# The head of a fused Mamba and mixture-of-experts kernel: where the second unit is normalised, who makes the first relus, and how the first quad's du is spread

## The diff under test

ScalarE normalises the second unit in two parts, one behind each of the first two silus. VectorE makes the two first relus, the second unit's h and a copy of B in SBUF. The first quad's du is spread by TensorE from SBUF into PSUM banks 5, 6 and 7, and VectorE multiplies it from there with the copy of B; the transfers that spread it by tile are gone, the stores of du stay. The second half's delta and du are made between the first scans. The second unit's convolution waits for the first inflows, and the idle matmuls ahead of the first step are 14 in place of 10. Declarations of semaphores are left out of the diff.

```diff
@@ -58,7 +58,7 @@
 
 FILLS = fill_order()
 KEPT_BUSY = {3: (4, "dt1", 1), 15: (3, "out", -1), 19: (6, "u1", 2), 23: (3, "z0", 2), 26: (4, "xn", -1), 28: (4, "xn", -1)}
-DRAINED_BY_DVE = {(w, u) for w in ("logits", "ranks") for u in range(UNITS)} | {("out", UNITS - 1)} | {("T", 1), ("u0", 1)}
+DRAINED_BY_DVE = {(w, u) for w in ("logits", "ranks") for u in range(UNITS)} | {("out", UNITS - 1)} | {("T", 1), ("u0", 1), ("dt0", 0), ("dt1", 0)}
 
 
 def fill_of(u, what):
@@ -241,6 +241,8 @@
 
         bank = [ctx.enter_context(nc.psum_tensor(f"bank{i}", [P, 512], F32)) for i in range(8)]
         dbank, Brep, ybank, fbank = bank[0:4], bank[4], bank[5], bank[6:8]
+        first_b = square[:].rearrange("p t d -> p (t d)")
+        first_du_bank = (bank[5], bank[6], bank[7], bank[5])
         xT_bank, h_bank, o_bank = bank[0:2], bank[2:4], bank[5:7]
 
 
@@ -399,11 +402,6 @@
                 sp.dma_start(du_d[0, 0].rearrange("m c (j t) -> j (m c) t", j=4)[j], du[32 * j:32 * j + 32, 0, :])\
                     .then_inc(s_duw0[j], 16)
 
-            def spread_first_du(j):
-                sp.wait_ge(s_duw0[j], 16)
-                sp.dma_start(flow[0][:, j, :], du_d[0, 0, 0, :, T * j:T * j + T].unsqueeze(0).broadcast_to([N, CH, T]))\
-                    .then_inc(s_dul0[j], 16)
-
             load_x(0)
             few = nc.allow_non_contiguous_dma(reason="a few hundred elements")
             few.__enter__()
@@ -425,8 +423,6 @@
             load_x(3)
             for j in ORDER[0:4:2]:
                 store_first_half(j)
-            for j in ORDER:
-                spread_first_du(j)
             spread_du(1)
             store_second_half()
             spread_du(2)
@@ -833,6 +829,18 @@
                     ins = nc.tensor.matmul(dbank[2 * odd + i][:], sel[rows, odd, q % 4, :], delta[u % 2][rows, q // 4, :])
                 ins.then_inc(s_dr, 1)
 
+            def spread_first_du(k):
+                i, odd = k % 2, k // 2
+                rows = slice(64 * i, 64 * i + 64)
+                pe.wait_ge(s_du, 1)
+                if k == 1:
+                    drained(pe, fill_of(0, "c"))
+                if k == 2:
+                    drained(pe, fill_of(1, "T"))
+                if k == 3:
+                    pe.wait_ge(s_bu0, 1)
+                nc.tensor.matmul(first_du_bank[k][:], sel[rows, odd, 0, :], du[rows, 0, :]).then_inc(s_dul0, 1)
+
             def add_states(Q):
                 u, q = Q // QUADS, Q % QUADS
                 pe.wait_ge(s_hc, 2 * Q + 2)
@@ -902,6 +910,9 @@
                 for g in range(STEPS):
                     if g % 2 == 0:
                         spread_pair((STEPS * j + g) // 2)
+                    if j == 0 and g in (0, 2):
+                        spread_first_du(g)
+                        spread_first_du(g + 1)
                     if g >= 11 and g % 4 == 3:
                         add_states(QUADS * j + (g - 11) // 4)
                     if g in (3, 7) and j >= 1:
@@ -956,8 +967,10 @@
 
             def first_host(g):
                 if g == 2:
+                    pe.wait_ge(s_bu0, 2)
                     conv_u(1, 0, (0, 1, 2, 3))
                 if g == 3:
+                    pe.wait_ge(s_bu0, 3)
                     conv_u(1, 1, (0, 1, 2, 3))
                 if g == 4:
                     proj_z(1, 0)
@@ -1006,7 +1019,7 @@
             spread_b(0)
             spread_c(0)
             xhat_T(1)
-            idle(10)
+            idle(14)
             for j in range(UNITS):
                 host(j)
             last = UNITS - 1
@@ -1063,13 +1076,14 @@
                 act.wait_ge(s_ff, f + 1)
                 return fbank[f % 2]
 
-            def xhats(u):
+            def xhats(u, ts=range(TT)):
                 act.wait_ge(s_frs, 4 * u + 4)
                 after(act, s_ff, fill_of(u - 1, "T") + 1 if u else 0)
-                for t in range(TT):
+                for t in ts:
                     ins = nc.scalar.activation(xhat[:, t, :], xin[u % 4][:, t, :], ACT.Identity, bias=nmr[:, t:t + 1],
                                                scale=rstd[:, t:t + 1])
-                ins.then_inc(s_xh, 1)
+                if TT - 1 in ts:
+                    ins.then_inc(s_xh, 1)
 
             def h_evac(u):
                 o = filled(u, "T")
@@ -1092,6 +1106,7 @@
                 for h in range(HALVES):
                     o = filled(0, ("u0", "u1")[h])
                     nc.scalar.activation(uc[0][:, h, :], o[:], ACT.Silu, bias=cb[:, h:h + 1]).then_inc(s_fd, 1)
+                    xhats(1, ((0, 1), (2, 3))[h])
                 act.wait_ge(s_z0, 1)
                 nc.scalar.activation(sz[0][:, 0, :], dbank[0][:], ACT.Silu)
 
@@ -1133,6 +1148,7 @@
             def one_plus(u):
                 act.wait_ge(s_e, u + 2)
                 if u == 1:
+                    act.wait_ge(s_dul0, 4)
                     for j in range(4):
                         act.wait_ge(s_duw0[j], 16)
                 after(act, s_duw[(u - 1) % 2], 64 * ((u - 1) // 2 + 1))
@@ -1160,8 +1176,6 @@
                     nc.scalar.activation(rest[:, h, :], rest[:, h, :], ACT.Exp, scale=-1.0).then_inc(s_e, 1)
                     act.wait_ge(s_e, h + 1)
                     nc.scalar.activation(minus_w[:, h, :], rest[:, h, :], ACT.Copy, bias=-1.0, scale=-1.0).then_inc(s_1pe0, 1)
-                    nc.scalar.activation(relu[:, h, :], o[:], ACT.Relu, bias=dtb[:, h:h + 1]).then_inc(s_fd, 1)
-                xhats(1)
                 act.wait_ge(s_pe, 7)
                 nc.scalar.activation(aexp[:], aexp[:], ACT.Exp).then_inc(s_aexp, 1)
                 for h in range(HALVES):
@@ -1400,30 +1414,48 @@
             nc.vector.tensor_copy(woutT[:].rearrange("p h c -> p (h c)"), bank[2][:, 0:256]).then_inc(s_pe, 1)
             nc.vector.tensor_copy(aexp[:], bank[3][:, 0:32]).then_inc(s_pe, 1)
             nc.vector.tensor_copy(b1T[:], bank[3][:, 32:64]).then_inc(s_pe, 1)
-            dve.wait_ge(s_aexp, 1)
-            nc.vector.tensor_scalar(negA[:], aexp[:], -1.0, None, ALU.mult).then_inc(s_negA, 1)
-
-            def add_log(u):
-                dve.wait_ge(s_ln, u)
-                nc.vector.scalar_tensor_tensor(delta[u % 2][:], minus_w[:], 1.0, delta[u % 2][:], ALU.add, ALU.add)\
-                    .then_inc(s_bend, 1)
-
-            def first_delta():
-                for h in range(HALVES):
-                    d = delta[0][:, h, :]
-                    dve.wait_ge(s_ln0, h + 1)
-                    nc.vector.scalar_tensor_tensor(d, minus_w[:, h, :], 1.0, d, ALU.add, ALU.add).then_inc(s_bend0, 1)
-                    dve.wait_ge(s_bend0, h + 1)
-                    dve.wait_ge(s_rl, 1)
-                    nc.vector.scalar_tensor_tensor(d, d, 0.0, relu[:, h, :], ALU.min, ALU.add).then_inc(s_dl, 1)
-                    dve.wait_ge(s_dl, h + 1)
-                    nc.vector.tensor_tensor(du[:, h, :], d, uc[0][:, h, :], ALU.mult).then_inc(s_du, 1)
+
+            def first_relu(h):
+                f = fill_of(0, ("dt0", "dt1")[h])
+                dve.wait_ge(s_ff, f + 1)
+                dve.wait_ge(s_abs, h + 1)
+                nc.vector.tensor_scalar(relu[:, h, :], fbank[f % 2][:], dtb[:, h:h + 1], 0.0, ALU.add, ALU.max)\
+                    .then_inc(s_fv, 1)
 
             def second_h():
                 f = fill_of(1, "T")
                 dve.wait_ge(s_ff, f + 1)
                 nc.vector.tensor_scalar(hT[1][:, TAPS - 1:], fbank[f % 2][:], gam[:], bet[:], ALU.mult, ALU.add)\
                     .then_inc(s_fv, 1)
+
+            dve.wait_ge(s_wb, 32)
+            for h in range(HALVES):
+                first_relu(h)
+            second_h()
+            dve.wait_ge(s_br, 1)
+            nc.vector.tensor_copy(first_b, Brep[:]).then_inc(s_fb, 1)
+            dve.wait_ge(s_aexp, 1)
+            nc.vector.tensor_scalar(negA[:], aexp[:], -1.0, None, ALU.mult).then_inc(s_negA, 1)
+
+            def add_log(u):
+                dve.wait_ge(s_ln, u)
+                nc.vector.scalar_tensor_tensor(delta[u % 2][:], minus_w[:], 1.0, delta[u % 2][:], ALU.add, ALU.add)\
+                    .then_inc(s_bend, 1)
+
+            def first_log(h):
+                d = delta[0][:, h, :]
+                dve.wait_ge(s_ln0, h + 1)
+                nc.vector.scalar_tensor_tensor(d, minus_w[:, h, :], 1.0, d, ALU.add, ALU.add).then_inc(s_bend0, 1)
+
+            def first_delta(h):
+                d = delta[0][:, h, :]
+                dve.wait_ge(s_bend0, h + 1)
+                dve.wait_ge(s_rl, 1)
+                nc.vector.scalar_tensor_tensor(d, d, 0.0, relu[:, h, :], ALU.min, ALU.add).then_inc(s_dl, 1)
+
+            def first_du(h):
+                dve.wait_ge(s_dl, h + 1)
+                nc.vector.tensor_tensor(du[:, h, :], delta[0][:, h, :], uc[0][:, h, :], ALU.mult).then_inc(s_du, 1)
 
             def second_u():
                 f = fill_of(1, "u0")
@@ -1438,12 +1470,23 @@
                 nc.vector.tensor_tensor(flow[Q % 3][:], flow[Q % 3][:], Brep[:].unsqueeze(1).broadcast_to([P, 4, T]),
```

(43 more changed lines are left out.)

## What the kernel has to compute

```python
h = (x - mu) / jnp.sqrt(var + EPS) * ln_gamma + ln_beta
u, z = jnp.split(jnp.einsum('bld,ed->bel', h, in_proj_w), 2, axis=1)
uc = _silu(causal_conv4(u, conv_w) + conv_b[None, :, None])
dt, Bm, Cm = jnp.split(jnp.einsum('bdl,ed->ble', uc, x_proj_w), [64, 80], axis=-1)
delta = softplus(jnp.einsum('blr,dr->bdl', dt, dt_proj_w) + dt_proj_b[None, :, None])
# state = exp(delta * A) * state + delta * uc * B ; y = sum over states of state * C
y = (ys + uc * D[None, :, None]) * _silu(z)
x = layernorm(x + y @ out_proj_w.T + x)
out = layernorm(x + x + topk_experts(x))      # gelu MLPs 128 -> 512 -> 128, K = 2 of E = 8
```

## The kernel as it stood

| | before |
|---|---|
| median of 3 runs | 772.81 us (769.42 to 773.18) |
| the profiled execution, its time | 773.31 us |
| its span in the trace | 771.4 us |
| busy share: VectorE, TensorE, GpSimd, ScalarE | 86%, 81%, 75%, 58% |
| VectorE busy in 37 to 60 us | 19.87 of 23.00 us |
| TensorE's granted clock in 37 to 60 us | 0.85 |
| VectorE busy in 60 to 116 us | 53.19 of 56.00 us |

### Profiler output for the unedited kernel

One profiled execution on the slowest core, in us unless ns is written; L12 is line 12 of the kernel. 1 busy time (PEld: TensorE's weight loads), 2 busy tenths in 40 slices (PEclk: granted clock), 3 DMA queues, 4 the chain that ended last, 5 costly groups with the idle time before them and its releaser, 6 DMA issues. The chain is left out here.

```text
span 771.4 us, 12172 instructions
## 1 busy us (share of the span) xinstructions
PE 623.9 (81%) x3197; PEld 304.9 (40%) x3216; DVE 660.0 (86%) x1283; ACT 448.6 (58%) x956; POOL 575.4 (75%) x546
## 2 busy tenths in 40 slices
PE   8768888987987887998798786676578999999920
PEld 4222223322332322332232231122143999999910
DVE  4289999999999999899998999999923788887855
ACT  2858487678566685757767665244310555555525
POOL 4445787986999899799989989887964456665634
PEclk9889999999998999899999978777679999999965
DMA  3095386567759658575674954966003687777754
GB/s 95 14 231 134 86 190 150 137 157 172 168 131 273 147 127 192 116 172 131 149 157 99 214 126 111 216 142 140 21 28 110 176 222 213 202 208 201 182 178 167
DMA packets 51171, 117.37 MB, mean 152 GB/s; under 512 B 8816, under 2 KB 25008, under 8 KB 43040
## 3 DMA queue, kind: packets, MB, share of 16 engines
q1 hardware_dynamic: 45344, 107.20, 57.0%
q0 software_dynamic: 4320, 8.99, 3.7%
q10 hardware_dynamic: 1440, 0.40, 0.2%
HBM read 100.21 MB, written 16.35 MB: 151 GB/s over the span
## 5 line engine op out<-in xcount | busy, mean ns | idle before, releaser
L564 POOL TENSOR_TENSOR hc<-hs,Crep 128x1024 f32<-128x1024 f32 x128 | 300.5, 2358 | 68.5 <-DVE hs L1455 51.4
L1455 DVE TENSOR_TENSOR_SCAN hs<-bank,state,flow 128x512 f32<-128x512 f32 x256 | 311.8, 1267 | 17.6 <-ACT bank L1175 7.0
L1175 ACT ACTIVATE bank<-bank,negA 128x512 f32<-128x512 f32 x256 | 164.4, 659 | 164.4 <-PE bank L833 155.6
L833 PE MATMUL bank<-delta,sel 64*128 64x512 f32 x512 | 161.1, 709 | 79.0 <-DVE hs L1455 78.7
L1438 DVE TENSOR_TENSOR flow<-flow,bank 128x2048 f32<-128x2048 f32 x63 | 142.8, 2267 | 0.6 <-DMA flow<-du_d 0.4
L1339 ACT ACTIVATE flow<-bank,b1T 128x128 f32<-128x128 f32 x284 | 81.0, 368 | 75.9 <-PE bank L1034 43.1
L833 PEld LDWEIGHTS bank<-delta,sel 64*128 64x128 f32 x512 | 42.5, 202 | 173.5 <-DVE hs L1455 134.1
L708 POOL DMA_INDIRECT results<-flow,idn x71 | 69.9, 984 | 33.0 <-issue 31.2
L842 PE MATMUL bank<-hc,kc 128*32 128x512 f32 x512 | 76.3, 671 | 8.2 <-POOL hc L564 8.2
L1042 PE MATMUL bank<-w_sb,flow 128*128 x568 | 75.5, 276 | 1.8 <-issue 1.4
L1034 PE MATMUL bank<-flow 128*128 128x128 f32 x568 | 75.7, 276 | 0.9 <-DVE flow L1613 0.5
(11 more groups left out here) (214 smaller groups left out, 866.8 us busy)
## 6 DMA issues: line engine op xcount, KB each, us to landing
flow<-du_d SPq DMA_DIRECT2D x63, 1024.0 KB
flow<-L_ffn_W SPq DMA_DIRECT2D x71, 256.0 KB
xg<-xs SPq DMA_DIRECT2D x71, 66.0 KB
du_d<-du SPq DMA_DIRECT2D x28, 128.0 KB
xin<-L_attn_x SPq DMA_DIRECT2D x8, 256.0 KB, 3.3
hs<-results SPq DMA_DIRECT2D x8, 256.0 KB, 4.7
out<-hc SPq DMA_DIRECT2D x8, 256.0 KB, 2.2
results<-flow,idn POOLq DMA_INDIRECT x71
```

The costliest lines, as they stand in the source:

```text
L564: nc.gpsimd.tensor_tensor(hc[:, Q % 2, two, :], hs[:, Q % 2, two, :], Crep[u % 3][:].unsqueeze(1).broadcast_to([P, 2, T]), ALU.mult).then_ ...
L833: ins = nc.tensor.matmul(dbank[2 * odd + i][:], sel[rows, odd, q % 4, :], delta[u % 2][rows, q // 4, :])
L1175: nc.scalar.activation(dbank[G % 4][:], dbank[G % 4][:], ACT.Exp, scale=negA[:, ch:ch + 1]).then_inc(s_ex, 1)
L1455: nc.vector.tensor_tensor_scan(hs[:, Q % 2, j, :], dbank[G % 4][:], flow[Q % 3][:, j, :], state[:, Q // QUADS % 2, Q % QUADS, j:j + 1], AL ...
```

## Forecast, written ahead of the run

It took VectorE's scans to bound the loop. The first scan would come 3.2 us earlier, of which 0.7 to 2.5 us stay, likeliest 2: about 770.8 us, 8 in 10 between 767.3 and 773.6.

## Timing with the edit

Run time stayed within half a per cent, down by 0.44%.

| | before | after |
|---|---|---|
| median (13 runs each) | 770.06 us (768.76 to 773.18) | 766.65 us (764.18 to 768.88) |
| ratio, 95% interval | | 0.9956 [0.9944, 0.9968] |
| the same, repeated on the chip of a later experiment | 769.53 us (23 runs) | 767.37 us (12 runs), 0.9969 [0.9953, 0.9985] |
| profiled execution, its span | 771.4 us | 764.6 us |
| VectorE, TensorE, GpSimd, ScalarE busy | 86, 81, 75, 58% | 87, 82, 75, 59% |

The kernel became 3.4 us faster, 0.44%; the repeat gives 2.2 us, 0.31%. The profiled executions differ by 6.8 us, more than the medians, so that difference is not the gain.

The account below looks back on a forecast made before the run.

Parts of the forecast that it names:

- The fillers' length: Ahead of the first spread on TensorE: fourteen fillers at 0.40 us each last until 35.5 us, 2 us longer than du needs.
- its 0.7 us: At the second unit's z: of its 0.93 us wait for VectorE's share of u, 0.7 us is left to gain.
- The second unit's convolution can't start earlier: In the head on TensorE: 7.11 us from 38.95, held until the first inflows leave its banks, ending near 46.3 us.
- What stays of it: Of the first scan's 3.2 us earlier start, 0.7 to 2.5 us stay in the kernel's time, likeliest 2.
- delta's half: In the head, after the first logarithm ends near 31.1 us: ready near 32.8 us, with du near 33.5.
- a fixed chain: Behind the convolution: z, the silu between two table loads and the seventh decay at 55.18 us follow in order.
- The third of the four scans: On VectorE: four scans ran without a gap from 53.35 us; now the third waits for the seventh decay.
- The way to slower: Under the convolution: the granted clock falls, its 7.11 us double, 779 us in all; any slower result was given 0.05.

## Afterwards

### Why the prediction was wrong

It forecast the right direction and too little: 770.8 us in a range that began at 767.3, and 766.65 us were measured. Of the 4.15 us between 770.8 and the measured time, 2.75 us are its starting point and 1.4 us the size of the gain.

**The fillers' length: the step that failed.** Ahead of the first step TensorE has fourteen filler matmuls, whose results nobody reads. The prediction took 0.40 us for each, from the trace before, and let them run from 29.7 to 35.5 us, 2 us longer than du needs. They took 3.19 us in all, 0.23 us each, began at 28.6 and ended at 31.8; TensorE then waited 0.47 us for delta. The 0.40 us had been measured at the lower granted clock: before the change TensorE had been idle for 2.98 us, waiting for the second unit's normalisation, and the clock stood at 0.50 from 29.4 to 36.2 us. The change moves that normalisation into ScalarE's earlier gaps; TensorE's wait there shrinks to 0.73 us, the clock stays at 1.00, and the first steps start at 32.23 instead of 36.70 us. A duration was carried over from a state which the change itself removes. An estimate in the prediction's own terms shows what this step is worth: with the first pair at 32.8 us, where it put delta, instead of 35.5, its 0.7 us become 3.4 us, and 3.4 us were measured.

**"The second unit's convolution can't start earlier": wrong for that reason.** The prediction held it at 38.95 us, since the first inflows must have left its banks. That wait is real (TensorE waited for the first inflows), but with the fillers gone by 31.8 us they came sooner, and the convolution started at 36.16 us and took 7.13 us as before.

**What stays of it.** The prediction let 0.7 to 2.5 us stay, likeliest 2. Its own terms give only the 0.7 us that z had left to gain; the 2 and the 2.5 us stand on no term, so that they come nearer to the measured gain is luck. The seventh decay came 3.76 us earlier, some 0.5 us of it because x landed sooner in that execution. At the end of the scan loop (the third quad from the last) the profiled kernel was still 3.3 us ahead (528.4 against 531.7 us), the sooner start again included; the medians differ by 3.4 us.

**Right:** delta's half was forecast near 32.8 us and du near 33.5; they were ready at 32.08 and 32.81, some 0.5 us of the difference being the sooner start. z, the silu between its table loads and the decay are indeed a fixed chain: in all five profiles in which TensorE spreads du, the seventh decay starts 15.26 or 15.27 us behind the convolution (36.16 and 51.42, 36.55 and 51.81, 41.04 and 56.31, 39.04 and 54.30, 37.80 and 53.07). The third of the four scans behind it did wait for this decay, 2.86 us.

**The base.** The prediction started from 772.81 us, the median of three runs; over 13 runs the kernel before took 770.06. This alone put the likeliest time 2.75 us too high. With the right base the forecast gain of 2 us would have meant 768.1, and the whole range would have stood 2.75 us lower, from 764.6 us on, with the measured time inside it.

**The way to slower.** The prediction feared that the clock would fall under the convolution and put 779 us on it, which its terms give with 0.7 us of gain (772.81 + 7.11 - 0.7 = 779.2). It didn't come: the granted clock was 1.00 from 12 to 50 us. With the fillers taken out it did fall, but ahead of the convolution, from 32.1 to 35.5 us, and that convolution too took 7.14 us.

**The main cause: both parts together.** The gain comes from the second unit's z, and with it the seventh decay, for which VectorE's scans wait: both start 3.76 us sooner. z waits for two chains. One is delta, the first pairs, the convolution on TensorE. The other is du, the first inflows, three scans on VectorE, and then VectorE's share of u. Before, they closed within a microsecond of each other: the second set z at 48.04 us, and TensorE had waited 0.93 us for it.

The traces do not begin alike: in each execution x lands at its own time. So the table has the first abs of the softplus too, which stands 20.2 to 20.6 us behind the first statistics in every trace, with the change and without, and the distance from it to the seventh decay. All times are us.

| kernel | first abs | convolution starts | VectorE's u ready | z starts | 7th decay | decay behind abs | ratio to before |
|---|---|---|---|---|---|---|---|
| before | 25.13 | 38.95 | 47.99 | 48.04 | 55.18 | 30.05 | 1 |
| spreads alone | 24.80 | 41.04 | 47.05 | 49.17 | 56.31 | 31.51 | 1.0022 [1.0002, 1.0043] |
| spreads, twelve more fillers | 24.55 | 39.04 | 45.04 | 47.16 | 54.30 | 29.75 | 1.0016 [0.9998, 1.0033] |
| ScalarE's relief alone | 24.65 | 34.19 | 46.26 | 46.31 | 54.89 | 30.24 | 1.0012 [0.9990, 1.0034] |
| relief, its waits filled | 24.88 | 34.42 | 47.15 | 47.20 | 54.34 | 29.46 | 0.9981 [0.9967, 0.9996] |
| both | 24.60 | 36.16 | 42.16 | 44.28 | 51.42 | 26.82 | 0.9956 [0.9944, 0.9968] |
| both, the repeat | 25.00 | 36.55 | 42.56 | 44.67 | 51.81 | 26.81 | 0.9969 [0.9953, 0.9985] |
| both, no fillers | 24.65 | 37.80 | 43.81 | 45.93 | 53.07 | 28.42 | 1.0004 [0.9984, 1.0024] |

With the spreads alone the kernel got 0.2% slower, as they cost TensorE 2 us ahead of the convolution. With the relief alone (normalisation moved, relus on VectorE, fourteen fillers) the time stood: VectorE waited 4.91 us for du's round trip, and TensorE for VectorE, so that a convolution 4.8 us earlier brought z forward by 1.7 us only. Behind those waits the lower clock stretched z from 1.99 to 3.42 us, which took the rest. Filling the waits with idle matmuls kept the clock up and gave 0.9981 [0.9967, 0.9996], with the decay still at 54.34. Only both parts bring VectorE's chain forward by 5.8 us and TensorE's by 2.8 us, and z by 3.76 us. The fillers belong to it: without them the clock stood at 0.50 from 32.1 to 35.5 us and the decay came 1.6 us later.

Counted from the first abs, both parts bring the decay forward by 3.23 us, and by 3.24 us in the repeat; without fillers it is 1.63 us, with the relief and its waits filled 0.59, with the spreads and more fillers 0.30; the relief alone loses 0.19 us and the spreads alone 1.46. Five of these seven figures lie in the interval of the measured change in time, taken in us from the ratio; the change without fillers lies 0.4 us outside (1.63 against at most 1.2 us) and the spreads with more fillers 0.15 us. So where the decay stands in the head accounts for most of what the times show, though not for all of it without the fillers.

The round trip itself: the Trainium skill, "DMA: Bandwidth & Descriptors", in the section on the anatomy of one DMA, puts some 2 us of fixed cost on a transfer, fitted there for those that GpSimd issues; an estimate from it is 4 us for the two transfers of the round trip. The trace has more: before, 5.5 us passed from the issue of du's store (36.05) to the first inflow (41.54), and 6.9 us with the relief alone (32.88 to 39.82).

**What stays open.** The head's gain doesn't pass through the scan loop unchanged in every execution. The repeat was 3.4 us ahead at the decay and 1.5 us at 530 us (530.2 against 531.7). Its trace loses 2.5 us at 376 to 392 us, where VectorE waits for decays, and the granted clock was 0.53 from 370 to 381 us. The traces of the relief alone, of the relief with its waits filled and of the change without fillers lose 1.9 to 2.5 us at the same place, with 0.53 to 0.56. The other four traces, with 0.84 to 1.00, lose nothing there. In all eight traces the loss goes with the low clock. That the clock is its cause, what makes it fall there, and how often it does were not tried, with one trace for each kernel but the changed one. Nor was it tried how the gain splits between the relus and the normalisation.

### What to carry to other kernels

A duration read at a lower granted clock holds only as long as what lowered the clock stays; read the clock of the stretch beside each TensorE time, and ask whether the change takes away the idle time ahead of it. Where two chains close on one instruction, price a change on both: halves that each gain nothing (1.0022 and 1.0012) can give 0.44% together. Compare two traces from an event ahead of the change: here up to 0.58 us of a decay that came sooner was only an earlier start. And take the time of the kernel before from more than three runs when the forecast gain is smaller than their spread.

### What the runs showed of the hardware

Ten filler matmuls of 128x512 bf16 took 4.47 us at the lower level, fourteen 3.19 us and ten 2.32 us at the upper one. A pair of fp32 spreads took 1.13 us at the upper level and 2.08 us at the lower. Idle stretches were not always followed by the same length of the lower level: 6.8 us before the change (29.4 to 36.2) and with the spreads alone (30.6 to 37.4), 3.4 us without the fillers (32.1 to 35.5), though TensorE had been idle 2.98 us in the first two and 3.49 us in the last. The same program had the clock at 0.84 in one execution and at 0.53 in another in the same 11 us of the scan loop. In the eight traces four quads there took 29.6 us where it was 0.84 to 1.00, and 31.5 to 32.1 us where it was 0.53 to 0.56. Du's round trip through memory varied too: 5.5, 6.9 and 7.6 us from the store's issue to the first inflow, the latter two with the stores issued 3 us earlier (32.88 and 33.12 us).
